# A row-fetching queue takes 40 rows a turn in place of 32, loading their addresses twenty at a time

**Profile.** The page is one execution under the profiler, slowest core; times in us unless marked ns, Lnnn a source line. Parts: engine busy times, 40 slices in busy tenths (PEclk is TensorE's granted clock), DMA queues, the critical chain, the costliest instruction groups (busy, mean ns, idle before and its releaser), DMA issues.

```text
span 2020.7 us, 48993 instructions
## 1 busy us (share of the span) xinstructions
PE 1341.8 (66%) x12880; PEld 1108.7 (55%) x12881; DVE 1048.1 (52%) x3153; ACT 792.7 (39%) x925; POOL 1517.5 (75%) x1611
## 2 busy tenths in 40 slices
PE   5577667776776777676666666666666666666666
PEld 5465556655555556555555555555555555555454
DVE  8664655555545555555544444444544444445454
ACT  5764333333434443433343333333333334333332
POOL 7777777777777777777777777777777777777775
PEclk9887888888888878888787888778877878887887
DMA  9633343333343344334333233333333333333322
GB/s 320 247 94 92 89 97 88 98 98 92 92 99 97 88 97 99 87 93 102 87 88 97 77 97 90 84 98 81 92 94 80 98 86 88 97 88 87 96 76 51
DMA packets 114579, 202.33 MB, mean 100 GB/s; under 512 B 36409, under 2 KB 69917, under 8 KB 114173
## 3 DMA queue, kind: packets, MB, share of 16 engines
q0 software_dynamic: 51392, 105.35, 21.6%
q1 hardware_dynamic: 55228, 91.86, 14.7%
q10 hardware_dynamic: 7680, 1.98, 0.7%
HBM read 186.25 MB, written 12.80 MB: 99 GB/s over the span
## 4 chain that ended last, share of the span: by engine, by line
POOL 38%; ACTq 19%; issue 18%; ACT 16%; PE 4%; DVE 3%; DMA 1%; DVEq 0%; SPq 0%; POOLq 0%
POOL XG L460 38%; ACTq L576 17%; ACT TB L593 5%; ACT TB L587 4%; ACT TB L590 4%; ACTq L565 1%; PE PW L878 1%; ACT XG L482 1%; DMA XG<-xp_scratch,IX 1%; PE PA L897 1%; DVE XG L776 1%; DVE TB L651 1%; DVE SCR L630 1%; PE PX L824 1%; PE PX L862 0%
## 5 line engine op out<-in xcount | busy, mean ns | idle before, releaser
L460 POOL DMA_INDIRECT XG<-xp_scratch,IX x1542 | 1455.6, 944 | 470.6 <-issue 463.0
L776 DVE SCALAR_TENSOR_TENSOR XG<-PW,CC,XG 128x128 f32<-128x128 f32 x1602 | 453.1, 344 | 435.3 <-DMA XG<-xp_scratch,IX 399.6
L587 ACT ACTIVATE TB<-PX 128x1024 f32<-128x1024 f32 x208 | 212.8, 1023 | 1039.8 <-PE PX L862 532.9
L875 PE MATMUL PW<-BPB,ones 128*128 128x512 bf16 x415 | 183.7, 443 | 563.3 <-DVE XG L776 558.8
L878 PEld LDWEIGHTS PW<-W,TB 128*128 128x128 f32 x3314 | 545.9, 234 | 20.0
L878 PE MATMUL PW<-W,TB 128*128 128x128 f32 x3314 | 548.9, 320 | 0.0
L731 DVE SCALAR_TENSOR_TENSOR TB<-PX,TB 128x1024 f32<-128x1024 f32 x208 | 254.2, 1222 | 347.1 <-ACT TB L593 336.5
L875 PEld LDWEIGHTS PW<-BPB,ones 128*128 128x128 bf16 x415 | 41.2, 99 | 674.2 <-issue 670.2
L897 PE MATMUL PA<-OH,XG 128*64 128x64 f32 x6408 | 296.1, 259 | 0.0
L897 PEld LDWEIGHTS PA<-OH,XG 128*64 128x64 f32 x6408 | 265.4, 171 | 31.3 <-issue 18.4
L862 PE MATMUL PX<-AT,W 51*128 51x256 f32 x1662 | 258.2, 432 | 2.6 <-ACT XG L482 2.6
(11 more groups left out here) (107 smaller groups left out, 538.1 us busy)
## 6 DMA issues: line engine op xcount, KB each, us to landing
HA<-xp_scratch ACTq DMA_DIRECT2D x3840, 0.5 KB
AT<-attr_b SPq DMA_DIRECT2D x104, 512.0 KB
HT<-xp_scratch SPq DMA_DIRECT2D x3092, 0.5 KB
XG<-xp_scratch,IX POOLq DMA_INDIRECT x1542, 2.7
AG<-zero SPq DMA_DIRECT2D x1, 6400.0 KB, 21.6
xp_scratch<-XG SPq DMA_DIRECT2D x24, 256.0 KB
XR<-x SPq DMA_DIRECT2D x24, 256.0 KB
out<-XR SPq DMA_DIRECT2D x24, 256.0 KB, 3.8
```

The lines of the kernel that those rows point to most:

```text
L460: e.indirect_dma_start(XG[q % XG_N][0:p, k * D:(k + 1) * D], None, xp, bass.IndirectOffsetOnAxis(ap=IX[0:p, t0 + k:t0 + k + 1], axis=0)).t ...
L587: e.activation(T, PXP[pair % 2][:, :], ACT.Abs).then_inc(s_ab, 1)
L776: ins = e.scalar_tensor_tensor(out=G, in0=weights(q)[0:p, k * D:(k + 1) * D], scalar=CC[0:p, t0 + k:t0 + k + 1], in1=G, op0=ALU.mult, op1= ...
L875: e.matmul(P[0:p, 0:n * D], ones[:, 0:p], BP[0][:, 0:n * D], start=True, stop=False, skip_group_check=True)
```

**Starting point.**

| | us |
|---|---|
| median of 3 runs | 2026.22 |
| lowest, highest | 2023.22, 2027.63 |
| the profiled execution's own time | 2022.45 |
| its span in the profile | 2020.7 |
| GpSimd busy | 1517.5 (75%) |
| TensorE busy | 1341.8 (66%) |
| VectorE busy | 1048.1 (52%) |
| ScalarE busy | 792.7 (39%) |

**Reference program.**

```python
h = jnp.maximum(_layernorm(x, axis=-1), 0.0)
C = 0.5 * (jnp.cos(edge_weight * PI / CUTOFF) + 1.0)
f = ssp(edge_attr @ mlp_w1 + mlp_b1)          # ssp = softplus - log 2
W = (f @ mlp_w2 + mlp_b2) * C[:, None]
xp = h @ lin1_w
msg = xp[src] * W
agg = jax.ops.segment_sum(msg, dst, num_segments=12500)
out = ssp(agg @ lin2_w + lin2_b) @ lin_w + lin_b
return x + out
```

**Modification.** SP fetches 40 rows a turn, with two address loads of 20 each, where it took 32 with four loads of 8. The tiles that SP fetches go from 25 (the last of them of 20 rows) to 31 (the last again of 20 rows), so 6 whole tiles more are left out by GpSimd: 1536 indirect gathers of `xp` where there were 1542. The quads concerned stand 12 or 16 apart where they stood 16 apart. The address table SI is laid out by turns and not by tiles. On ScalarE the count of 20 rows a pair stays; four rows follow the issue of Abs and four that of Exp, where three did, and 12 follow Ln, where 14 did.

```diff
-ROWS = 32
-NH = (NCH - 3 - 2) * ROWS // TILE
-HQ = {18 + (j + 1) * TILE * CHQ // ROWS: j for j in range(NH) if 18 + (j + 1) * TILE * CHQ // ROWS < NQ - 2}
+ROWS = 40
+TURNS = NCH - 3
+HQ = {18 + -(-(j + 1) * TILE // ROWS) * CHQ: j for j in range((TURNS - 2) * ROWS // TILE)}
+HQ = {q: j for q, j in HQ.items() if q < NQ - 2}
 HQ[NQ - 2] = len(HQ)
...
-        SI = sb("SI", [NH, TILE], i32)
+        SI = sb("SI", [TURNS, ROWS], i32)
...
-            def fetch(a, b):
-                n = a
-                while n < b:
-                    j, p = n // TILE, n % TILE
-                    m = min(8 - n % 8, b - n)
-                    if p == 0 and j >= HT_N:
-                        e.wait_ge(s_sc, HAND[j - HT_N] + 1)
+            def fetch(turn):
+
+                for h in range(0, ROWS, ROWS // 2):
+                    n0 = turn * ROWS + h
+                    if n0 >= END:
+                        return
                     _, at = nc.values_load_multi_w_load_instructions(
-                        SI[j:j + 1, p:p + m], engines=[mybir.EngineType.SP], min_val=0, max_val=ROW * (NODES - 1),
+                        SI[turn:turn + 1, h:h + ROWS // 2], engines=[mybir.EngineType.SP], min_val=0, max_val=ROW * (NODES - 1),
...
-                    for i, v in enumerate(at):
-                        e.dma_start(HT[j % HT_N][p + i:p + i + 1, :].bitcast(u8), row(v)).then_inc(s_r[j % HT_N], 16)
-                    n += m
+                    for n, v in zip(range(n0, END), at):
+                        j, p = n // TILE, n % TILE
+                        if p == 0 and j >= HT_N:
+                            e.wait_ge(s_sc, HAND[j - HT_N] + 1)
+                        e.dma_start(HT[j % HT_N][p:p + 1, :].bitcast(u8), row(v)).then_inc(s_r[j % HT_N], 16)
...
-                fetch(min(END, (k - AT_N) * ROWS), min(END, (k - AT_N + 1) * ROWS))
+                fetch(k - AT_N)
...
                     e.activation(T, PXP[pair % 2][:, :], ACT.Abs).then_inc(s_ab, 1)
-                    fetch(3)
+                    fetch(4)
                     e.wait_ge(s_ab, pair + 1)
                     e.activation(T, T, ACT.Exp, scale=-1.0).then_inc(s_ex, 1)
-                    fetch(3)
+                    fetch(4)
...
-                    fetch(PAIR_ROWS - 6)
+                    fetch(PAIR_ROWS - 8)
```

More of the change, by code:

```diff
@@ L1103 @@
         "src_a": turns(tiles(g["src"]).T[[q * QT + 1 for q in A_HAND]], AB, 2 * PAIR_ROWS),
-        "src_h": _np.ascontiguousarray(tiles(g["src"]).T[[quad(q)[0] for q in HAND]]),
+        "src_h": turns(tiles(g["src"]).T[[quad(q)[0] for q in HAND]], TURNS, ROWS),
         "zero": _np.zeros((NWIDE * WIDE,), _np.float32),
```

**Predicted.** GpSimd's unbroken run of 1542 gathers was taken to bound the kernel; 2026.2 us less 7.5 us for six gathers at 1.25 us each gave 2018.7 us, predicted as 2019 us, range 2014 to 2024.

**After the run.** New time over old: 0.9955, so close to no change.

| | before | after |
|---|---|---|
| median, us | 2023.26 (5 runs) | 2014.96 (5 runs) |
| lowest, highest, us | 2022.06, 2027.63 | 2014.50, 2016.61 |
| span of the profiled execution, us | 2020.7 | 2014.8 |

The ratio is 0.9955, with a 95% interval of 0.994 to 0.9969, so 6 to 12 us faster; the forecast was 7.5 us. The profiled execution of after was the slowest of its five (2016.61 us).

What follows compares the result with a forecast made beforehand.

Steps and rivals of the forecast that it cites:

- six gathers fewer in GpSimd's unbroken run: GpSimd's gathers of xp, never waiting for a buffer, bound the kernel; six fewer at 1.25 us each save 7.5 us.
- the tail behind it: After the last gather's start: 11.6 us of sums, last layers and store, which the change doesn't touch.
- The 7.5 us: Saving on GpSimd from six gathers at 1.25 us each, all of it on the path.
- The forecast of 2019 us: Whole kernel: 2026.2 us less 7.5 us, 2018.7 us, given as 2019 us with a range of 2014 to 2024.
- ScalarE's order of rows: ScalarE: two rows more under Abs and Exp, two fewer after Ln; its cycle shouldn't grow.
- a tenth or two: ScalarE: the rows added under Abs and Exp can hold these back by a tenth or two of a microsecond each.
- SP's slack: SP must bear the new rows; 0.8 to 1.6 us of slack stay in each turn of about 18.5 us.
- The slack to begin with: SP before the change: waited 4.05 us a turn on average, 198.5 us over 49 turns.
- The address loads: SP's turn: the two address loads that fall away might be worth some tenths of a microsecond each.
- The growth of a turn: SP: eight rows more at 0.406 us each add at most 3.2 us, about 2.4 us with fewer address loads.
- The case on the other side: SP rows at 0.48 us: turns overrun about 1 us, attribute blocks late, about 2100 us; slower by over 0.2%: 0.12.
- the 18.5 us of the prediction: Length of SP's turn, four quads, about 18.5 us; an overrun of about 1 us was to make attribute blocks late.

**Why the prediction was right, and where one of its steps missed.**

**The main cause: six gathers fewer in GpSimd's unbroken run.** The prediction said that GpSimd sets the end, that it never waits for a buffer, and that six indirect gathers at 1.25 us each, 7.5 us, come off the path. The change measured 2014.96 us against 2023.26 us, a ratio of 0.9955 (0.994 to 0.9969), that is 6 to 12 us. With all the new fetching of SP and ScalarE kept but the six gathers put back, the kernel took 2025.3 us beside 2025.6 us for the kernel before: nothing gained. With six gathers left out of the kernel before, their rows fetched by nobody and nothing else changed, it took 2017.4 us, a ratio of 0.9957: all of it gained. In the profiled pair the last gather starts 5.75 us earlier and the tail behind it is the same within 0.2 us.

**The size.** The 7.5 us lie within the measured interval. The forecast of 2019 us counted them off a median of 2026.2 us of three executions; five have 2023.26 us, which less 7.5 would be 2015.8 us, against the measured 2014.96 us. So 3 of the 4 us between forecast and result lie in the starting number. The profiled pair of executions shows 5.9 us, because GpSimd once waited 1.9 us for a buffer near 140 us. Waits of 1.4 to 2.2 us at that place stand in four of the five traces with 40 rows a turn and in none of those with 32; the fifth, with the six gathers kept, has none. In the four TensorE starts on the edges at 121.3 to 122.8 us, in the others at 119.9 to 120.7 us; whether the change brings that later start was not isolated.

**ScalarE's order of rows.** The prediction held that one row more beside each of Abs and Exp delays the passes a little and doesn't lengthen the kernel. The second was right: with nothing but ScalarE's order changed, the ratio was 1.0001 (0.9992 to 1.001). The delay was 0.3 us for each of Exp and Ln in the changed kernel, where "a tenth or two" was forecast: issuing four rows takes 1.25 to 1.5 us, longer than the passes of 1.02 and 1.06 us that they should hide behind.

**The step that missed: SP's slack.** The prediction left SP 0.8 to 1.6 us of slack in each turn. In the stretch of 600 to 1600 us its waits fell from 198.5 us to 6.8 us, which is about 0.1 us a turn. Three terms were mis-sized.

- The slack to begin with: 4.05 us is 198.5 us over the 49 waits, but the stretch has 54 turns, so it was 3.7 us a turn.
- The address loads: going from four loads of 8 to two of 20 was to spare up to 0.8 us; a load of 8 takes 0.79 us and one of 20 takes 1.47 us, so it spares 0.2 us.
- The growth of a turn: it was put at 2.4 to 3.2 us, the same for each. SP's own work grew from 14.7 to 18.3 us in the mean, by 3.6 us. A plain turn grew by 2.8 us; one right behind a load of x went from 14.2 to 15.1 us up to 17.9 to 25.1 us, since the issues themselves took longer there. No term stood for that, and why they do was not isolated.

**Why the lost slack cost nothing.** The engines that consume the rows start at about 122 us, when GpSimd is over 20 quads ahead, and catch up. Before, VectorE waited for gathered rows from about 940 us on, 401.8 us in all; after, it waited 105.5 us, all of it behind 1500 us. SP's late attribute blocks (14 us of waiting on TensorE) and late loads of x (56.2 us on VectorE) only moved that meeting. GpSimd goes at 19.2 us for four quads (1919 us over 400 quads), and SP's turn for four quads was 18.1 us on average: 1.1 us a turn with which to catch up, and the catching up was done by about 1520 us of 2015.

**The case on the other side.** It was said that rows at 0.48 us each in place of 0.406 would put a turn 1 us over 18.5 us and bring the time to about 2100 us. Plain turns took 0.39 us a row (15.56 us for 40). A turn behind a load of x could come to the feared price (18.99 us for 40), but only some did. With five address loads of 8 in place of two of 20, a turn took 18.45 us on average, TensorE waited 183 us for blocks, and the kernel still took 2019.6 us beside 2025.6 us, a ratio of 0.9964 (0.9951 to 0.9977). There VectorE caught up with the gathers only at about 1900 us. So 18.45 us cost nothing that these runs resolve (about 3 us), but it is near the limit: by this reckoning the limit lies below GpSimd's 19.2 us, since the late start has to be made up too. Where it lies, and what a turn beyond it costs, was not tried; the 18.5 us of the prediction was the mean pace of a stretch in which the other engines were still catching up, and no run contradicts it as a limit.

**What to carry to other kernels.**

Where one engine runs without a break from early on to the end, count its instructions: each one taken off is worth its full pitch (here 1.25 us), as long as the others still catch up with it. Work moved to a queue with idle time cost nothing that these runs resolve (about 3 us) at 18.1 and at 18.45 us a turn, against 19.2 us for the same work on the bound engine. Take that pace from the bound engine itself, and leave a margin below it for what the other engines have to make up before the end. The place to read the margin is the time at which they first wait for the bound engine: it went from about 940 us to 1520 us by the change, to 1900 us with more address loads, and to 1820 us in the changed kernel with 12 further gathers left out outright, which were still worth 14.9 us at the last gather. Were it to reach the end, the gathers would no longer set the time. And when a queue's slack is worked out, divide by its turns and not by its waits, and look at its longest turns beside the plain ones.

**What the runs showed of the hardware.**

- **A load of addresses into SP's registers** took 0.79 us for 8 words and 1.47 us for 20 (medians), which would be about 0.34 us fixed and 0.057 us a word, an estimate from these two. The Trainium skill, "DMA: Bandwidth & Descriptors", section "Latency and other measured facts", gives `tensor_load` a floor of about 600 ns. The shortest here with 8 words was 573 ns, close to it; the growth with the number of words is what made larger loads a small gain.
- **A small issue can outlast the pass beside it.** Four single-row DMAs on ScalarE took 1.25 to 1.5 us where three took 0.82 us, as the timelines near 500 us show. These are after and then before:

```profile
510.51 1.48 ACTq L578 DMA_DIRECT2D HA<-xp_scratch  x4
512.04 1.06 ACT L592 ACTIVATE TB<-TB 128x1024 f32<-128x1024 f32 x1 [0.58 <-ACT TB L589]
```
```profile
514.03 0.82 ACTq L576 DMA_DIRECT2D HA<-xp_scratch  x3
515.01 1.06 ACT L590 ACTIVATE TB<-TB 128x1024 f32<-128x1024 f32 x1
```

- **A transfer of 256 KB took five times as long to land.** The loads of x took 3.8 us from issue to landing before and 19.8 us after (medians). Least, median and most, before and then after:

```profile
DMA to landing us min/median/max: 2.6/3.8/4.1
```
```profile
DMA to landing us min/median/max: 4.9/19.8/24.6
```

After, such a load is followed at once by an attribute block and 40 rows on the same queue, since SP no longer waits between them. With five address loads of 8, where the block follows at once as well but SP's row fetches are spread out more, the median was 9.0 us. The longest issue of a block, 0.8 us before and 4.5 us after, was 1.9 us there. That the crowding of this queue is the reason fits these numbers and was not tested by itself. The Trainium skill, "DMA: Bandwidth & Descriptors", section "Issuing engines are not separate DMA queues", says that DMAs of all issuing engines run on the same 16 DMA engines and interleave there, which would allow such a delay; the traces show the delay and not its place.
